# Quad-wide shift transfers, reflected rows copied by GpSimd, and new engine orders behind the first quad of a two-convolution block

## The chip, the cores and the metric

One core of a Trainium2 chip. The metric is the device time of one execution in microseconds (us), the median of several executions; lower is better. PE is TensorE, DVE is VectorE, ACT is ScalarE, POOL is GpSimd and SP is SyncE, which here only issues DMA transfers.

## The reference

```python
# x: (16, 32, 48, 48) float32
def _L0_conv_ref(x, weight, bias):        # 9x9, zero padding 4
    w = _gaussian_kernels(weight, 9)      # normalised rotated Gaussians, (32, 32, 9, 9)
    return conv(x, w, padding=4) + bias
def _L1_conv_ref(x, weight):              # 5x5, reflected padding 2 (written by FFT)
    ...
def _gn(v, G=16, eps=1e-05):              # normalise each image over groups of 2 channels
    ...
x = x + _L0_conv_ref(_gn(x), L0_conv_weight, L0_conv_bias)
x = x + _L1_conv_ref(_gn(x), L1_conv_weight)
```

## The kernel before

The 16 images are 8 pairs, and two pairs make a quad. Layer 1 (the 9x9 convolution) runs by quads on partitions that are (row mod 4, channel), layer 2 (the 5x5) by pairs on partitions that are 2x2 blocks of pixels; both use a Winograd-like transform along the rows, so that each quad has 8 and each pair 6 streams, and every stream is multiplied in float16 as high and low parts. TensorE goes through quad 0, quad 1, pair 0, pair 1, quad 2, pair 2, quad 3 and pairs 3 to 7, in this order. For layer 2, SyncE waits until a quad of `X` is updated by layer 1, then moves a pair into the padded buffer `Z` (`shift`) and the unchanged values to the output (`prefill`); ScalarE normalises `Z` into `P2` (`normalise2`), VectorE makes the streams (`streams2`), ScalarE their high parts and the negated low parts (`high_two`), and a GpSimd transfer adds the rest (`lows2`). There is one `P2` and one set of float32 streams for all pairs. Every engine runs its steps in a fixed order written out by hand, and waits on semaphores between them; the statistics of a quad go through one small TensorE matmul (`stats`), whose place is also fixed.

Of the kernel before, what the change touches and what calls it, by code (L numbers as in the profile page):

```python
# [26 lines left out]
ALU = mybir.AluOpType  # L27
# [10 lines left out]
P = 128  # L38
# [3 lines left out]
IMG = 2  # L42
# [73 lines left out]
ZDMA = 14  # L116
# [22 lines left out]
STATS_AFTER = {("quad", 1, 4): (2, 0), ("quad", 1, 6): (1, 2), ("quad", 2, 0): (1, 3), ("quad", 2, 2): (2, 1),  # L139
               ("quad", 3, 0): (2, 2), ("pair", 4, 2): (2, 3)}  # L140
# [30 lines left out]
def build(nc, x, w0, bias, w1, tables, out):  # L171
    with ExitStack() as ctx:
# [99 lines left out]
        z_loaded = [sem(f"z_loaded{b}") for b in range(2)]  # L272
        prefilled = [sem(f"prefilled{n}") for n in range(NP)]
# [161 lines left out]
        def _(sp):  # L435
# [3 lines left out]
            def shift(n):  # L439

                zf = Z[n % 2]
                sp.wait_ge(out_done[1], 20 * (n // 2 + 1))
                wait(sp, norm_done[2], 2 * IMG * (n - 1))
                done = z_loaded[n % 2]
                for q in range(2):
                    src = pair(n)[:, (1 - q) * PLANE:(2 - q) * PLANE]
                    at, p0 = 1 - q, 2 * q * C
                    body, far = at + U2 * ROW, at + T * ROW
                    sp.dma_start(zf[p0:p0 + 2 * C, body:body + PLANE], src[C:3 * C, :]).then_inc(done, 16)  # L449
                    sp.dma_start(zf[p0 + C:p0 + 2 * C, at:at + PLANE], src[0:C, :]).then_inc(done, 16)  # L450
                    sp.dma_start(zf[p0:p0 + C, at + ROW:at + ROW + PLANE], src[3 * C:P, :]).then_inc(done, 16)  # L451
                    sp.dma_start(zf[p0:p0 + C, at:at + ROW], src[C:2 * C, 0:ROW]).then_inc(done, 16)  # L452
                    sp.dma_start(zf[p0 + C:p0 + 2 * C, far:far + ROW], src[2 * C:3 * C, PLANE - ROW:PLANE]).then_inc(done, 16)  # L453
                    far += U2 * ROW
                    sp.dma_start(zf[p0:p0 + C, far:far + ROW], src[C:2 * C, PLANE - ROW:PLANE]).then_inc(done, 16)  # L455
                    sp.dma_start(zf[p0 + C:p0 + 2 * C, far:far + ROW], src[2 * C:3 * C, 0:ROW]).then_inc(done, 16)  # L456

            def prefill(n):

                sp.wait_ge(out_done[1], 20 * (n // 2 + 1))  # L460
                for q in range(2):
                    for a in range(2):
                        sp.dma_start(dram_pair(out, n)[2 * q * C:2 * (q + 1) * C, a * PLANE:(a + 1) * PLANE],  # L463
                                     pair(n)[2 * a * C:2 * (a + 1) * C, q * PLANE:(q + 1) * PLANE]).then_inc(prefilled[n], 16)
# [27 lines left out]
        def _(dve):  # L492
# [312 lines left out]
            def streams2(n):  # L805

                dve.wait_ge(norm_done[2], 2 * IMG * (n + 1))
                if n == 0:
                    dve.wait_ge(wl2_done, 2)
# [6 lines left out]
                def free(g):  # L816
                    wait(dve, negative_done, 3 * (n - 1) + g + 1)
                    wait(dve, lo2_landed[g], 16 * n)

                free(0)  # L820
                dve.wait_ge(parts2_done, 2 * n + 1)
                tt(s32_2[:, 0, :], alpha2[:, 0, :], alpha2[:, 1, :], ALU.add).then_inc(s_done[2], 1)
                tt(s32_2[:, 1, :], alpha2[:, 0, :], alpha2[:, 1, :], ALU.subtract).then_inc(s_done[2], 1)  # L823
                free(1)
                dve.wait_ge(parts2_done, 2 * n + 2)
                stt(s2_rows(3), deltas(0)[:, 1, :, :], 2.0, deltas(1)[:, 0, :, :], ALU.mult, ALU.add).then_inc(s_done[2], 1)
                stt(s2_rows(4), deltas(0)[:, 1, :, :], -2.0, deltas(1)[:, 0, :, :], ALU.mult, ALU.add).then_inc(s_done[2], 1)
                free(2)
                stt(s32_2[:, 4:6, :].rearrange("p i (t y) -> p i t y", y=ROW2), deltas(0), -4.0, deltas(1), ALU.mult, ALU.add).then_inc(s_done[2], 1)
# [15 lines left out]
            def rows1(qd, g):  # L845
                for which, src, factors in ((0, ps1, EVEN_ROWS), (1, pd1, ODD_ROWS)):
                    dve.wait_ge(mid_done[1], 6 * qd + 2 * g + which + 1)
                    for i in range(3):
                        k = 2 * i + which
                        if g > 0:  # L850
                            dve.wait_ge(out_done[1], 20 * qd + 8 if g == 1 else 20 * qd + 8 + 3 * which + i + 1)
                        stt(out1(qd, k), tiled1(src[:, :]), factors[g][i], out1(qd, k), ALU.mult, ALU.add).then_inc(out_done[1], 1)  # L852
# [36 lines left out]

            def streams1_near(qd):  # L890
                outer_sum1(qd)
                inner1(qd)
                stream1(qd, 1)
                stream1(qd, 2)

            def streams1_ends(qd):
                end_part1(qd, 7)
                end_part1(qd, 0)
                stream1(qd, 7)
                stream1(qd, 0)  # L900

            def streams1_wide(qd):
                first_wide1(qd)
                second_wide1(qd)
                for i in (5, 6, 3, 4):
                    stream1(qd, i)

            def low_halves(n, ks):
                for k in ks:
                    low_half(n, k)  # L910

            def out2(n):
                middle2(n, 0)
                middle2(n, 1)
                rows2(n)
                end2(n, 4)
                end2(n, 5)

            def first_quad():
# [66 lines left out]
                rows1(0, 0)  # L986
                streams1_near(1)
                middle1(0, 1)
                end1(0, 2)
                end1(0, 3)  # L990
                near1(1)
                far1(1)
                rows1(0, 1)
                streams1_ends(1)
                middle1(0, 2)
                rows1(0, 2)
                streams1_wide(1)

            def second_quad():
                layer2_scale()  # L1000
                layer2_sums()
                middle1(1, 0)
                rows1(1, 0)
                end1(1, 2)
                end1(1, 3)
                small_stats(2, 0)
                low_layer2()
                streams2(0)
                small_stats(1, 2)
                middle1(1, 1)  # L1010
                rows1(1, 1)
                streams2(1)
                middle1(1, 2)
                streams1_near(2)
                rows1(1, 2)
                middle2(0, 0)
                near1(2)
                far1(2)
                streams1_ends(2)
                middle2(0, 1)  # L1020
                rows2(0)
                end2(0, 4)
                end2(0, 5)
                streams1_wide(2)
                out2(1)
                small_stats(1, 3)

            def third_quad():

                small_stats(2, 1)  # L1030
                middle1(2, 0)
                rows1(2, 0)
                end1(2, 2)
                end1(2, 3)
                streams2(2)
                middle1(2, 1)
                rows1(2, 1)
                streams1_near(3)
                middle1(2, 2)
                rows1(2, 2)  # L1040
                near1(3)
                far1(3)
                streams1_ends(3)
                out2(2)
                streams1_wide(3)

            def fourth_quad():

                streams2(3)
                small_stats(2, 2)  # L1050
                middle1(3, 0)
                rows1(3, 0)
                streams2(4)
                end1(3, 2)
                end1(3, 3)
                middle1(3, 1)
                rows1(3, 1)
                middle1(3, 2)
                rows1(3, 2)

            def last_steps():
                for i in range(QI):
                    last_plain_sum(i)
                out2(3)
                streams2(5)
                small_stats(2, NQ - 1)
                streams2(6)
                out2(4)
                streams2(7)
                out2(5)  # L1070
                out2(6)
                out2(7)

            first_quad()
            second_quad()
            third_quad()
            fourth_quad()
            last_steps()


        @block.scalar
        def _(act):
# [97 lines left out]
            def highs2(n):  # L1180
# [479 lines left out]
```

## Time and profile before

| | |
|---|---|
| time, median of 3 runs (lowest, highest) | 284.35 us (284.35, 284.6) |
| the profiled execution's own time | 282.84 us |
| its span in the trace | 281.0 us |
| mean granted TensorE clock | 0.906 |
| busy: PE, DVE, ACT, POOL | 226.0, 208.3, 174.5, 43.4 us |
| PE waits, the largest | L1545 for VectorE 10.0, for a low-part transfer 8.6, for ScalarE 8.0; L1465 for ScalarE 6.5 us |

The span in 40 slices of 7.0 us, by the page: a digit is the busy share of a slice in tenths, and PEclk is the granted TensorE clock in tenths of full speed.

```profile
PE   5699999889999595189999997299999934925960
PEld 5377776667788463147787775277777722513740
DVE  5999996999398693799477866796757967509850
ACT  6898899976943639679976174676543267237200
PEclk9999999999999977759999999599999995595896
```

The span is that of the recorded instructions and transfers; the execution's own time lies 1.8 us above it, and the unprofiled median 3.4 us.

### The profile page before, as it was taken

How to read it: one execution, taken by the hardware profiler on the slowest of the kernel's cores; microseconds unless marked ns; L12 is line 12 of the kernel's file. 1: busy time of each engine (PE TensorE's matmuls, PEld its weight loads, DVE VectorE, ACT ScalarE, POOL GpSimd, SP SyncE). 2: the span in 40 equal slices, each digit the busy share in tenths (PEclk: the TensorE clock that was granted, in tenths of full speed). 3: DMA queues.
4: the chain of work that ended last, by engine and by line, in shares of the span. 5: the costliest groups of instructions: out<-in, count | busy, mean ns of one | idle time of the engine just before them, and what ended most of it. 6: DMA issues, size and time to landing. Idle time of an engine off the chain costs nothing. (4 is left out here: it accounts for less than half of the span.)

```text
span 281.0 us, 4982 instructions
## 1 busy us (share of the span) xinstructions
PE 226.0 (80%) x1768; PEld 169.0 (60%) x1768; DVE 208.3 (74%) x456; ACT 174.5 (62%) x337; POOL 43.4 (15%) x54
## 2 busy tenths in 40 slices
PE   5699999889999595189999997299999934925960
PEld 5377776667788463147787775277777722513740
DVE  5999996999398693799477866796757967509850
ACT  6898899976943639679976174676543267237200
POOL 1000000411200303002301211132210130402310
PEclk9999999999999977759999999599999995595896
DMA  7940122222584335049971622799340398931955
GB/s 214 407 165 3 47 68 66 48 28 30 115 161 121 46 40 64 5 86 155 225 146 27 68 28 61 139 203 147 65 50 4 86 192 172 128 75 20 135 86 84
DMA packets 18984, 28.15 MB, mean 100 GB/s; under 512 B 5904, under 2 KB 12688, under 8 KB 18960
## 3 DMA queue, kind: packets, MB, share of 16 engines
q0 software_dynamic: 6720, 10.91, 30.0%
q1 hardware_dynamic: 11808, 16.77, 20.6%
q8 instruction: 14, 0.23, 0.3%
q10 hardware_dynamic: 432, 0.15, 0.3%
q14 instruction: 10, 0.08, 0.1%
HBM read 5.51 MB, written 9.44 MB: 53 GB/s over the span
## 5 line engine op out<-in xcount | busy, mean ns | idle before, releaser
L1522 PE MATMUL banks<-hi,whl 128*128 128x368 f16 (+2 forms) x320 | 90.1, 323 | 0.5 <-ACT hi L1162 0.5
L1529 PE MATMUL banks<-hi,whl 128*128 128x184 f16 (+2 forms) x512 | 76.1, 247 | 1.0 <-DMA whl<-work 1.0
L1529 PEld LDWEIGHTS banks<-hi,whl 128*128 128x128 f16 x512 | 49.0, 99 | 18.3 <-DMA whl<-work 1.3
L1522 PE MATMUL banks<-lo,whl 128*128 128x368 f16 (+2 forms) x160 | 47.2, 321 | 1.7 <-DMA lo<-s 1.1
L1545 PE MATMUL banks<-hi,wh 128*128 128x288 f16 x144 | 30.7, 329 | 22.0 <-DVE pd L868 10.0
L1103 ACT ACTIVATE junk<-X 128x576 bf16<-128x576 f32 x58 | 39.4, 680 | 2.7 <-DVE X L852 1.0
L1529 PE MATMUL banks<-lo,whl 128*128 128x184 f16 (+2 forms) x256 | 37.7, 245 | 0.0
L1545 PE MATMUL banks<-lo,wh 128*128 128x288 f16 x144 | 30.8, 330 | 8.6 <-DMA lo<-w2f 8.6
L1545 PEld LDWEIGHTS banks<-hi,wh 128*128 128x128 f16 x144 | 14.7, 109 | 31.3 <-DVE pd L868 11.4
L1417 POOL DMA_DIRECT2D lo<-w2f x24 | 20.5, 854 | 83.3 <-ACT lo L1178 83.3
L1522 PEld LDWEIGHTS banks<-hi,whl 128*128 128x128 f16 x320 | 31.1, 100 | 3.2 <-issue 0.8
L1177 ACT CAST hi<-w2f 128x624 f16<-128x624 f32 x24 | 16.8, 701 | 25.6 <-DVE w2f L823 25.6
L1545 PE MATMUL banks<-hi,wl 128*128 128x288 f16 x144 | 30.4, 326 | 0.0
L1529 PEld LDWEIGHTS banks<-lo,whl 128*128 128x128 f16 x256 | 24.3, 98 | 8.2
L1545 PEld LDWEIGHTS banks<-lo,wh 128*128 128x128 f16 x144 | 15.8, 111 | 15.4 <-DMA lo<-w2f 9.2
L1169 ACT CAST hi<-s 128x768 f16<-128x768 f32 x12 | 9.9, 825 | 22.3 <-issue 22.3
L1150 ACT ACTIVATE work<-work,gof,gsc 128x676 f32<-128x676 f32 x16 | 14.4, 948 | 13.9 <-issue 9.8
L1410 POOL DMA_DIRECT2D lo<-s x12 | 11.5, 960 | 61.1 <-ACT lo L1170 61.1
L1545 PEld LDWEIGHTS banks<-hi,wl 128*128 128x128 f16 x144 | 15.8, 110 | 6.3
L1136 ACT ACTIVATE P<-X,gof,gsc 128x336 f32<-128x336 f32 x30 | 17.6, 656 | 1.1 <-DVE gof L708 1.1
L852 DVE SCALAR_TENSOR_TENSOR X<-pd,X 128x384 f32<-128x384 f32 x36 | 18.1, 559 | 0.0
L852 DVE SCALAR_TENSOR_TENSOR X<-ps,X 128x384 f32<-128x384 f32 x36 | 18.1, 558 | 0.0
(156 smaller groups left out, 346.7 us busy)
## 6 DMA issues: line engine op xcount, KB each, us to landing
X<-in_x SPq DMA_DIRECT2D x8, 576.0 KB, 9.8
out<-X SPq DMA_DIRECT2D x32, 144.0 KB, 3.7
out<-work POOLq DMA_DIRECT2D x8, 576.0 KB, 6.3
lo<-w2f POOLq DMA_DIRECT2D x24, 156.0 KB, 3.7
lo<-s POOLq DMA_DIRECT2D x12, 192.0 KB, 4.4
work<-X SPq DMA_DIRECT2D x16, 144.0 KB, 2.7
work<-X SPq DMA_DIRECT2D x32, 72.0 KB, 2.4
whl<-work SPq DMA_DIRECT2D x24, 64.0 KB, 2.0
```

The lines of the kernel that those rows point to most:

```text
L852: stt(out1(qd, k), tiled1(src[:, :]), factors[g][i], out1(qd, k), ALU.mult, ALU.add).then_inc(out_done[1], 1)
L1103: nc.scalar.activation(waste, image(n, m), function, accum_out=sums[c][:, col:col + 1]).then_inc(sums_done[c], 1)
L1136: ins = nc.scalar.activation(dst, src, ACT.Identity, bias=gof[1][:, i:i + 1], scale=gsc[1][:, i:i + 1])
L1150: nc.scalar.activation(dst[:, :, m, :], src, ACT.Identity, bias=gof[2][:, i:i + 1], scale=gsc[2][:, i:i + 1]).then_inc(norm_done[2], 1)
L1169: nc.scalar.copy(hi[1][:, at, :], s32_1[:, at, :]).then_inc(hi_done[1], 2)
L1177: nc.scalar.copy(hi[2][:, b, at, :], s32_2[:, at, :]).then_inc(hi_done[2], 1)
L1410: pool.dma_start(lo[1][:, at, :], s32_1[:, at, :], accum_op=ALU.add).then_inc(lo1_landed[g], 16)
L1417: pool.dma_start(lo[2][:, b, at, :], s32_2[:, at, :], accum_op=ALU.add).then_inc(lo2_landed[g], 16)
L1522: ins = nc.tensor.matmul(dst.rearrange("p h q r x -> p (h q r) x")[:, :, o0:o1], weights, src[:, :, o0 + dx // 2:o1 + dx // 2], start=begi ...
L1529: ins = nc.tensor.matmul(dst[:, :, q, :, o0:o1], weights, src[:, :, 1 - q, :, o0 + e:o1 + e], start=False, stop=ends and q == 1)
L1545: ins = nc.tensor.matmul(dst, wbuf[2][:, k, a * P:(a + 1) * P], src[:, :, a:a + HW], start=(part == 0 and a == 0), stop=(part == 2 and a = ...
```

## The change

`shift` and `prefill` take a whole quad instead of a pair. A quad's shift is six transfers (the 14 of each of its pairs held eight single rows of 6 KB), and a prefill is four transfers per quad. The reflected rows are no longer transferred: GpSimd copies them inside the buffer in four instructions per quad (`halo_rows`), once all six transfers have landed. `normalise2` waits for those copies. The next quad's shift waits for both pairs of the quad before to be normalised. Behind the first quad, the orders of VectorE, ScalarE and GpSimd are new and in finer steps (`streams2` is split into `parts2` and three `stream2`, `rows1` into halves, `normalise1` and `channel_sums` into single images), and four of the `stats` matmuls stand at later or earlier places. TensorE's order of quads and pairs, and the arithmetic, stay.

```diff
-ZDMA = 14
+ZDMA = 6
-STATS_AFTER = {("quad", 1, 4): (2, 0), ("quad", 1, 6): (1, 2), ("quad", 2, 0): (1, 3), ("quad", 2, 2): (2, 1),
-               ("quad", 3, 0): (2, 2), ("pair", 4, 2): (2, 3)}
+STATS_AFTER = {("quad", 1, 3): ("mean",),
+               ("quad", 1, 4): ((2, 0),),
+               ("quad", 1, 6): ((1, 2),),
+               ("quad", 2, 0): ((1, 3),),
+               ("quad", 2, 3): ((2, 1),),
+               ("quad", 3, 2): ((2, 2),),
+               ("pair", 4, 0): ((2, 3),)}
...
-            def shift(n):
...
+            def shift(qd):
+
+                sp.wait_ge(out_done[1], 20 * (qd + 1))
+                wait(sp, norm_done[2], 4 * IMG * qd)
+                quad = X[:, 2 * qd * PAIR:2 * (qd + 1) * PAIR].rearrange("p (n q e) -> p n q e", n=2, q=2)
+                both = work[:, 0:2 * ZAT].rearrange("p (n e) -> p n e", n=2)
                 for q in range(2):
...
+                    src, at, p0 = quad[:, :, 1 - q, :], 1 - q, 2 * q * C
+                    body = at + U2 * ROW
+                    for dst, first, of in ((both[p0:p0 + 2 * C], body, src[C:3 * C]), (both[p0 + C:p0 + 2 * C], at, src[0:C]),
+                                           (both[p0:p0 + C], at + ROW, src[3 * C:P])):
+                        sp.dma_start(dst[:, :, first:first + PLANE], of).then_inc(z_loaded, 16)
...
-            for qd in range(NQ):
-                shift(2 * qd)
-                prefill(2 * qd)
-                prefill(2 * qd + 1)
-                shift(2 * qd + 1)
+            shift(0)
+            prefill(0)
+            shift(1)
+            prefill(1)
+            shift(2)
+            prefill(2)
+            shift(3)
+            prefill(3)
...
             def normalise2(n):
-                act.wait_ge(z_loaded[n % 2], ZDMA * 16 * (n // 2 + 1))
+                act.wait_ge(z_ready, 4 * (qd + 1))
...
+            def halo_rows(qd):
+
+                both = work[:, 0:2 * ZAT].rearrange("p (n e) -> p n e", n=2)
+                pool.wait_ge(z_loaded, ZDMA * 16 * (qd + 1))
+                for q in range(2):
+                    rows = both[:, :, 1 - q:1 - q + 2 * U2 * ROW].rearrange("p n (r y) -> p n r y", y=ROW)
+                    for r in range(2):
+                        at = slice((2 * q + r) * C, (2 * q + r + 1) * C)
+                        last = 2 * U2 - 1
+                        dst, src = ((slice(0, last + 1, last), slice(U2, last, T - 1)) if r == 0 else
+                                    (slice(T, last + 1, U2), slice(last - 1, T, 1 - T)))
+                        nc.gpsimd.tensor_copy(rows[at, :, dst, :], rows[at, :, src, :]).then_inc(z_ready, 1)
...
             # GpSimd, end of its order
+            low2(5, 0)
+            halo_rows(3)
+            low2(5, 1)
...
             # VectorE, the part from the last quad of layer 1 on
-                streams2(4)
...
-            def last_steps():
-                for i in range(QI):
-                    last_plain_sum(i)
-                out2(3)
-                streams2(5)
-                small_stats(2, NQ - 1)
-                streams2(6)
-                out2(4)
-                streams2(7)
-                out2(5)
-                out2(6)
-                out2(7)
+                parts2(5)
+                stream2(5, 0)
+                stream2(5, 1)
                 middle1(3, 2)
+                rows1(3, 2, 0)
+                rows1(3, 2, 1)
+                middle2(3, 0)
+                last_plain_sum(0)
+                last_plain_sum(1)
+                last_plain_sum(2)
+                last_plain_sum(3)
+                middle2(3, 1)
+                small_stats(2, 3)
+                rows2(3)
+                end2(3, 4)
+                end2(3, 5)
+                stream2(5, 2)
+                middle2(4, 0)
+                parts2(6)
+                stream2(6, 0)
+                stream2(6, 1)
+                middle2(4, 1)
...
             # ScalarE, the end of its order
-            reads2(3)
-            channel_sums(2, NQ - 1, range(4), shared=True)
-            highs2(5)
-            standard_deviation(2, NQ - 1)
+            high_two(5, 0)
+            read_m2(3, 1)
+            channel_sums(2, 3, range(0, 1), shared=True)
...
+            standard_deviation(2, 3)
+            read_m2(4, 0)
+            high_two(5, 1)
             normalise2(6)
-            reads2(4)
-            highs2(6)
+            read_m2(4, 1)
+            high_two(5, 2)
+            read_m2(5, 0)
+            high_two(6, 0)
+            high_two(6, 1)
             normalise2(7)
```

## Rows read from the trace of the kernel before

**Rows 1.** Chain that ended last, from 213 us: start, length (us), what.
```profile
214.06 2.44 DVE X L852 x5
...
225.32 0.61 SPq L463
...
233.48 1.81 SPq L449
...
240.53 9.75 issue
250.28 1.81 ACT work L1150 x2
```

**Rows 2.** Timeline of the tail: start, length, engine, line, operation, idle before and its releaser.
```profile
227.58 0.16 DVE L689 COPY mom<-banks 128x8 f32<-128x8 f32 x1
...
234.46 1.45 DVE L814 TENSOR_TENSOR arg<-work 128x1248 f32<-128x1248 f32 x1
```

**Rows 3.** Waits of TensorE over the span: instruction, releaser, total us, times, longest us.
```profile
PE banks L1465 <- ACT junk L1103: 6.5, 1, 6.5
```

More of the change, by code:

```diff
@@ L271, in build @@
         stage_loaded = sem("stage_loaded")
-        z_loaded = [sem(f"z_loaded{b}") for b in range(2)]
-        prefilled = [sem(f"prefilled{n}") for n in range(NP)]
+        z_loaded = sem("z_loaded")
+        z_ready = sem("z_ready")
+        prefilled = [sem(f"prefilled{n}") for n in range(NQ)]
         stored = [sem(f"stored{b}") for b in range(2)]
@@ L437, in load @@
                 sp.dma_start(pair(n), dram_pair(x, n)).then_inc(x_loaded[n], 16)
-            def shift(n):
[L441 to L444, printed above, removed]
-                for q in range(2):
[L446 to L456, printed above, removed]
@@ L461, in prefill @@
+            def prefill(qd):
+                sp.wait_ge(out_done[1], 20 * (qd + 1))
+                at = slice(2 * qd * PAIR, 2 * (qd + 1) * PAIR)
+                dst = out[:, at].rearrange("p (n a e) -> p n a e", n=2, a=2)
+                src = X[:, at].rearrange("p (n q e) -> p n q e", n=2, q=2)
                 for q in range(2):
                     for a in range(2):
-                        sp.dma_start(dram_pair(out, n)[2 * q * C:2 * (q + 1) * C, a * PLANE:(a + 1) * PLANE],
-                                     pair(n)[2 * a * C:2 * (a + 1) * C, q * PLANE:(q + 1) * PLANE]).then_inc(prefilled[n], 16)
+                        sp.dma_start(dst[2 * q * C:2 * (q + 1) * C, :, a, :], src[2 * a * C:2 * (a + 1) * C, :, q, :]).then_inc(prefilled[qd], 16)
@@ L814, in streams2, with stream2 @@
                 tt(delta2, halves[:, :, ROW2:U2 * ROW2], halves[:, :, 0:T * ROW2], ALU.subtract).then_inc(parts2_done, 1)
[L816 to L829, printed above, removed]
+            def stream2(n, g):
+                if n == 0:
+                    dve.wait_ge(wl2_done, 2)
+                wait(dve, negative_done, 3 * (n - 1) + g + 1)
+                wait(dve, lo2_landed[g], 16 * n)
+                dve.wait_ge(parts2_done, 2 * n + (1 if g == 0 else 2))
+                if g == 0:
+                    tt(s32_2[:, 0, :], alpha2[:, 0, :], alpha2[:, 1, :], ALU.add).then_inc(s_done[2], 1)
+                    tt(s32_2[:, 1, :], alpha2[:, 0, :], alpha2[:, 1, :], ALU.subtract).then_inc(s_done[2], 1)
+                elif g == 1:
+                    stt(s2_rows(3), deltas(0)[:, 1, :, :], 2.0, deltas(1)[:, 0, :, :], ALU.mult, ALU.add).then_inc(s_done[2], 1)
+                    stt(s2_rows(4), deltas(0)[:, 1, :, :], -2.0, deltas(1)[:, 0, :, :], ALU.mult, ALU.add).then_inc(s_done[2], 1)
+                else:
+                    stt(s32_2[:, 4:6, :].rearrange("p i (t y) -> p i t y", y=ROW2), deltas(0), -4.0, deltas(1), ALU.mult, ALU.add).then_inc(s_done[2], 1)
             def product1(qd, k):
@@ L843, in middle1, with rows1 @@
                 stt(pd1[:, :], product1(qd, k), -f, mb1[:, :], ALU.mult, ALU.add).then_inc(mid_done[1], 1)
[L845 to L852, printed above, removed]
+            def rows1(qd, g, which):
+                src, factors = ((ps1, EVEN_ROWS), (pd1, ODD_ROWS))[which]
+                dve.wait_ge(mid_done[1], 6 * qd + 2 * g + which + 1)
+                for i in range(3):
+                    k = 2 * i + which
+                    if g > 0:
+                        dve.wait_ge(out_done[1], 20 * qd + 8 if g == 1 else 20 * qd + 8 + 3 * which + i + 1)
+                    stt(out1(qd, k), tiled1(src[:, :]), factors[g][i], out1(qd, k), ALU.mult, ALU.add).then_inc(out_done[1], 1)
             def end1(qd, k):
@@ L985, in first_quad, with later_steps @@
                 low_kernel(6)
-                rows1(0, 0)
-                streams1_near(1)
+            def later_steps():
+                rows1(0, 0, 0)
+                outer_sum1(1)
+                inner1(1)
+                stream1(1, 1)
+                stream1(1, 2)
+                near1(1)
+                rows1(0, 0, 1)
+                far1(1)
+                end1(0, 2)
+                end_part1(1, 7)
+                end_part1(1, 0)
+                stream1(1, 7)
+                stream1(1, 0)
@@ L1000, in second_quad @@
+                rows1(0, 2, 1)
+                second_wide1(1)
+                middle1(1, 0)
+                rows1(1, 0, 0)
+                stream1(1, 3)
+                rows1(1, 0, 1)
                 layer2_scale()
+                stream1(1, 4)
                 layer2_sums()
-                middle1(1, 0)
-                rows1(1, 0)
+                small_stats(2, 0)
                 end1(1, 2)
                 end1(1, 3)
-                small_stats(2, 0)
                 low_layer2()
-                streams2(0)
@@ L1009, in second_quad @@
-                small_stats(1, 2)
-                middle1(1, 1)
-                rows1(1, 1)
-                streams2(1)
+                parts2(0)
+                stream2(0, 0)
+                middle1(1, 1)
+                stream2(0, 1)
+                stream2(0, 2)
+                small_stats(1, 2)
+                rows1(1, 1, 0)
+                parts2(1)
+                stream2(1, 0)
+                rows1(1, 1, 1)
+                stream2(1, 1)
                 middle1(1, 2)
-                streams1_near(2)
@@ L1015, in second_quad @@
-                rows1(1, 2)
+                stream2(1, 2)
+                outer_sum1(2)
                 middle2(0, 0)
-                near1(2)
-                far1(2)
-                streams1_ends(2)
+                inner1(2)
+                stream1(2, 1)
+                stream1(2, 2)
                 middle2(0, 1)
@@ L1022, in second_quad @@
                 end2(0, 4)
+                near1(2)
                 end2(0, 5)
-                streams1_wide(2)
-                out2(1)
-                small_stats(1, 3)
-            def third_quad():
+                far1(2)
+                end_part1(2, 7)
+                rows1(1, 2, 0)
+                end_part1(2, 0)
+                stream1(2, 7)
+                stream1(2, 0)
+                rows1(1, 2, 1)
+                first_wide1(2)
+                stream1(2, 5)
+                middle2(1, 0)
@@ L1030, in third_quad @@
+                stream1(2, 6)
+                second_wide1(2)
+                small_stats(1, 3)
+                stream1(2, 3)
+                middle2(1, 1)
+                stream1(2, 4)
+                middle1(2, 0)
+                rows1(2, 0, 0)
+                rows2(1)
                 small_stats(2, 1)
-                middle1(2, 0)
-                rows1(2, 0)
+                end2(1, 4)
+                rows1(2, 0, 1)
+                end2(1, 5)
                 end1(2, 2)
                 end1(2, 3)
-                streams2(2)
+                parts2(2)
@@ L1036, in third_quad @@
+                stream2(2, 0)
+                outer_sum1(3)
+                stream2(2, 1)
+                inner1(3)
+                stream2(2, 2)
+                stream1(3, 1)
+                stream1(3, 2)
                 middle1(2, 1)
[L1037 to L1040, printed above, removed]
+                rows1(2, 1, 0)
                 near1(3)
                 far1(3)
-                streams1_ends(3)
-                out2(2)
@@ L1045, in third_quad @@
-                streams1_wide(3)
-            def fourth_quad():
-                streams2(3)
+                end_part1(3, 7)
+                end_part1(3, 0)
+                rows1(2, 1, 1)
+                first_wide1(3)
+                middle1(2, 2)
+                rows1(2, 2, 0)
+                rows1(2, 2, 1)
+                stream1(3, 7)
+                stream1(3, 0)
+                parts2(3)
+                stream1(3, 5)
+                middle2(2, 0)
+                middle2(2, 1)
@@ L1050, in fourth_quad @@
+                second_wide1(3)
+                stream2(3, 0)
+                stream2(3, 1)
+                stream1(3, 6)
+                rows2(2)
+                stream1(3, 3)
+                middle1(3, 0)
+                stream2(3, 2)
+                stream1(3, 4)
+                end2(2, 4)
                 small_stats(2, 2)
-                middle1(3, 0)
-                rows1(3, 0)
-                streams2(4)
+                rows1(3, 0, 0)
+                end2(2, 5)
+                rows1(3, 0, 1)
@@ new lines, in later_steps @@
+                end2(3, 5)
[5 more added lines that the diff above has]
+                middle2(4, 1)
+                rows2(4)
+                end2(4, 4)
+                end2(4, 5)
+                stream2(6, 2)
+                middle2(5, 0)
+                parts2(7)
+                stream2(7, 0)
+                stream2(7, 1)
+                middle2(5, 1)
+                rows2(5)
@@ L1074, in _ @@
+                end2(5, 4)
+                end2(5, 5)
+                stream2(7, 2)
+                middle2(6, 0)
+                middle2(6, 1)
+                rows2(6)
+                end2(6, 4)
+                end2(6, 5)
+                middle2(7, 0)
+                middle2(7, 1)
+                rows2(7)
+                end2(7, 4)
+                end2(7, 5)
             first_quad()
[L1075 to L1078, printed above, removed]
+            later_steps()
@@ L1178, in high_two @@
                 nc.scalar.mul(lo[2][:, b, at, :], s32_2[:, at, :], -1.0).then_inc(negative_done, 1)
-            def highs2(n):
-                for g in range(3):
-                    high_two(n, g)
             def read_m1(qd, g):
@@ L1301, in _ @@
             turn_kernel(6, wh)
-            normalise1(1, range(1))
+            normalise1(1, range(0, 1))
+            normalise1(1, range(1, 2))
+            normalise1(1, range(2, 3))
             turn_kernel(6, wl)
-            normalise1(1, range(1, QI - 1))
+            high_two1(1, 0)
+            channel_sums(1, 2, range(0, 1))
             read_m1(0, 1)
-            channel_sums(1, 2, range(2))
-            high_two1(1, 0)
+            channel_sums(1, 2, range(1, 2))
+            high_two1(1, 1)
@@ L1308, in _ @@
             read_m1(0, 2)
-            channel_sums(1, 2, range(2, 4))
-            high_two1(1, 1)
+            channel_sums(1, 2, range(2, 3))
+            channel_sums(1, 2, range(3, 4))
+            read_m1(1, 0)
+            high_two1(1, 2)
             layer2_magnitude()
-            channel_sums(2, 0, range(2))
-            high_two1(1, 2)
+            channel_sums(2, 0, range(0, 1))
+            channel_sums(2, 0, range(1, 2))
+            channel_sums(2, 0, range(2, 3))
+            channel_sums(2, 0, range(3, 4))
@@ L1329, in _ @@
+            high_two(0, 1)
+            normalise1(2, range(0, 1))
+            high_two(0, 2)
+            normalise1(2, range(1, 2))
+            normalise1(2, range(2, 3))
+            high_two(1, 0)
+            normalise1(2, range(3, 4))
+            high_two(1, 1)
             read_m2(0, 0)
+            high_two(1, 2)
+            read_m2(0, 1)
+            channel_sums(1, 3, range(0, 1))
             high_two1(2, 0)
-            channel_sums(1, 3, range(1))
-            read_m2(0, 1)
+            read_m2(1, 0)
@@ L1345, in _ @@
             read_m1(2, 0)
-            normalise1(3, range(2))
+            high_two1(2, 2)
+            channel_sums(2, 1, range(2, 3))
+            channel_sums(2, 1, range(3, 4))
+            normalise1(3, range(0, 1))
             standard_deviation(2, 1)
+            high_two1(2, 3)
             normalise2(2)
-            normalise1(3, range(2, 4))
-            highs2(2)
             read_m1(2, 1)
+            normalise1(3, range(1, 2))
+            normalise1(3, range(2, 3))
+            normalise1(3, range(3, 4))
@@ L1365, in _ @@
-            normalise2(4)
-            highs2(4)
+            channel_sums(2, 2, range(0, 1))
+            channel_sums(2, 2, range(1, 2))
+            channel_sums(2, 2, range(2, 3))
+            read_m1(3, 0)
+            channel_sums(2, 2, range(3, 4))
+            high_two1(3, 2)
+            high_two(3, 0)
+            standard_deviation(2, 2)
+            high_two(3, 1)
+            high_two(3, 2)
+            normalise2(4)
+            high_two1(3, 3)
             read_m1(3, 1)
+            high_two(4, 0)
@@ L1384, in _ @@
+            normalise2(7)
+            high_two(6, 2)
+            read_m2(5, 1)
+            high_two(7, 0)
+            read_m2(6, 0)
+            high_two(7, 1)
+            read_m2(6, 1)
+            high_two(7, 2)
+            read_m2(7, 0)
+            read_m2(7, 1)
         @block.gpsimd
@@ L1424, in _ @@
             normalise_last(1)
-            lows1(1, range(4))
-            lows2(0)
-            lows2(1)
-            lows1(2, range(2))
-            store(0)
-            lows1(2, range(2, 4))
-            store(1)
-            lows2(2)
-            lows1(3, range(2))
+            low1(1, 0)
+            low1(1, 1)
+            low1(1, 2)
+            halo_rows(0)
+            low1(1, 3)
+            low2(0, 0)
+            low2(0, 1)
+            low2(0, 2)
+            low2(1, 0)
+            low2(1, 1)
+            low2(1, 2)
+            low1(2, 0)
+            store(0)
+            low1(2, 1)
+            halo_rows(1)
+            low1(2, 2)
+            low1(2, 3)
+            low2(2, 0)
+            low2(2, 1)
+            low2(2, 2)
+            store(1)
+            low1(3, 0)
+            low1(3, 1)
+            low1(3, 2)
+            low2(3, 0)
+            halo_rows(2)
+            low2(3, 1)
+            low2(3, 2)
+            low1(3, 3)
+            low2(4, 0)
+            low2(4, 1)
+            low2(4, 2)
             store(2)
-            lows1(3, range(2, 4))
-            lows2(3)
-            lows2(4)
+            low2(5, 0)
+            halo_rows(3)
+            low2(5, 1)
             store(3)
-            lows2(5)
-            lows2(6)
+            low2(5, 2)
+            low2(6, 0)
+            low2(6, 1)
             store(4)
-            lows2(7)
+            low2(6, 2)
+            low2(7, 0)
+            low2(7, 1)
             store(5)
+            low2(7, 2)
             store(6)
@@ L1622, in _ @@
                         layer2(n, k)
-                    if (kind, n, k) == ("quad", 1, 3):
-                        weight_mean()
-                    if (kind, n, k) in STATS_AFTER:
-                        stats(*STATS_AFTER[kind, n, k])
+                    for what in STATS_AFTER.get((kind, n, k), ()):
+                        if what == "mean":
+                            weight_mean()
+                        else:
+                            stats(*what)
 def kernel(x, L0_conv_weight, L0_conv_bias, L1_conv_weight):
```

118 lines of the change are left out of this document (40 added, 78 removed).

## The prediction

> The span is set by TensorE's supply, not by its work. The last update of X ends at 216.50, and SyncE's queue then issues one transfer after another: the first pair's shift, eight prefills from 225.32, and the last pair's shift only from 233.48. The last pair's normalisation starts at 250.28, after 9.75 us in which ScalarE only waits [rows 1]. Its other condition, P2 read by the stream preparation of the pair before, was met at 235.91 (234.46 and 1.45) [rows 2]. The change issues six transfers for both pairs at once, ahead of the prefills, so about 14.4 us of wait (250.28 less 235.91) lie on the path and should go.
>
> The last statistics, too, reach VectorE earlier: their copy at 227.58 stands behind a whole pair's streams [rows 2]; I give the new order 4 us there. Further up, TensorE stops 6.5 us at the statistics matmul that stands after the first stream of the last quad [rows 3]; two streams later that wait should mostly vanish, and I count 4 us of it.
>
> Against this: the first pair now waits for both pairs' larger transfers and four GpSimd copies behind a low-part transfer in GpSimd's order; VectorE becomes the limit of the last pairs once normalisation is early; and a fixed fine order can put a step ahead of a late input. I allow 5.4 us. Sum: 284.35 - 14.4 - 4 - 4 + 5.4, so 267 us.
>
> The strongest way to the other side: the finer orders make TensorE wait in the middle stages, where it now runs at full clock, each stop also lowering the granted clock; with 16 us of such stops beyond the allowance and the statistics' gains lost, the time would be near 291 us.
>
> I predict 267 us, with 8 in 10 between 257 and 277. Chances: faster by over 0.2% 0.93, within 0.2% 0.01, slower by over 0.2% 0.06.

## The result, and the profile after

The change makes the kernel 43 us faster, far below the range of the prediction.

| | before | after |
|---|---|---|
| time, median (lowest, highest) of the runs taken side by side | 284.48 us (284.35, 284.89) | 241.46 us (241.16, 241.82) |
| ratio, 95% interval | | 0.8486 (0.8471 to 0.8501) |
| span in the trace | 281.0 us | 239.7 us |
| mean granted TensorE clock | 0.906 | 0.975 |
| busy: PE, DVE, ACT, POOL | 226.0, 208.3, 174.5, 43.4 us | 215.2, 207.8, 174.6, 51.1 us |

VectorE and ScalarE have the same work as before. TensorE has the same 1768 matmuls and is 10.8 us shorter at them, which is clock. The page of after, the span in 40 slices of 6.0 us:

```profile
PE   4899999986999998799999999999999999589920
DVE  4989999689998898999995989999979897699940
ACT  5888898976879669999784985398985263896400
PEclk9999999999999999799999999999999999979995
```

The holes of before in TensorE's row (slices 13, 15, 16, 25, 32, 33, 35 and 36, counted from 0) are gone but for a short one near the end (slice 34). TensorE goes through its stages in the same order in both kernels, so its timeline gives a table by stage (start of a stage to start of the next, us; the sums of its waits are from the same rows, busy time and clock from the view by windows):

| stage | before | after | difference | waits, before and after | clock, before and after |
|---|---|---|---|---|---|
| to the end of quad 1 | 94.4 | 93.8 | -0.6 | | |
| pairs 0 and 1 | 33.8 | 18.0 | -15.8 | 13.7, 2.6 | 0.75, 0.91 |
| quad 2 and pair 2 | 41.5 | 42.0 | +0.5 | 0, 0.2 | 1.00, 1.00 |
| quad 3 | 42.8 | 34.6 | -8.2 | 6.5, 0 | 0.92, 1.00 |
| pairs 3 to 7 | 59.2 | 42.4 | -16.8 | 17.0, 5.5 | 0.80, 0.96 |
| last VectorE steps and store | 9.4 | 8.9 | -0.5 | | |

The differences add to 41.4 us, those of the spans to 41.3. The two views by windows, of before and then of after, have the stages in question as rows. After a stretch's start, end and length come the busy times of PE, its weight loads (PEld), DVE, ACT and POOL, each with its number of instructions, then PEclk, the DMA share and GB/s (PEclk is the granted clock: 1.00 is the level of 2.4 GHz, and a mean between 0.5 and 1 mixes it with that of 1.2 GHz):

```profile
94.40:128.10 33.70, 20.04 (x109) 12.29 (x109) 25.18 (x54) 24.34 (x47) 7.28 (x9) 0.75 0.38 54
...
169.70:212.50 42.80, 36.31 (x316) 28.44 (x315) 29.07 (x62) 25.31 (x47) 8.96 (x10) 0.92 0.64 109
212.50:271.60 59.10, 42.15 (x273) 28.75 (x271) 40.80 (x90) 25.13 (x45) 11.16 (x13) 0.80 0.62 107
```
```profile
93.80:111.80 18.00, 15.39 (x110) 11.22 (x109) 17.62 (x37) 17.79 (x35) 6.28 (x8) 0.91 0.56 65
...
153.90:188.40 34.50, 34.50 (x316) 27.40 (x315) 30.75 (x65) 25.34 (x47) 10.41 (x14) 1.00 0.63 113
188.40:230.80 42.40, 36.75 (x274) 26.65 (x271) 37.39 (x85) 25.07 (x45) 12.75 (x17) 0.96 0.93 158
```

Each gain is waits plus clock: for pairs 0 and 1 the waits fall by 11.1 us and TensorE's busy time by 4.7 us (20.04 less 15.39), for the last pairs by 11.4 and 5.4 us. A stretch of a window can be 0.1 us off the table's stage, whose bounds are rounded there.

The chain of after around the last update of `X`, which answers to [rows 1]:

```profile
190.93 1.50 DVE X L856 x3
192.45 0.65 SPq L456
...
197.28 1.55 DMA work<-X
...
199.46 3.84 issue
203.30 1.81 ACT work L1213 x2
```

and from the timeline of after the first statistics step of the last quad and pair 6's stream preparation, which answer to [rows 2], with pair 7's normalisation:

```profile
196.68 0.16 DVE L694 COPY mom<-banks 128x8 f32<-128x8 f32 x1
...
206.66 1.45 DVE L817 TENSOR_TENSOR arg<-work 128x1248 f32<-128x1248 f32 x1
...
211.41 1.79 ACT L1213 ACTIVATE work<-work,gof,gsc 128x676 f32<-128x676 f32 x2
```

Pair 7's normalisation starts at 211.41, 19.0 us behind the end of `X` (192.43); before it was 33.8 us (250.28 less 216.50). It has no idle time ahead of it. Pair 6's is now what waits: 3.84 us, until GpSimd has copied the reflected rows. In TensorE's waits of after, the one of [rows 3] (6.5 us at the statistics matmul, for ScalarE) is gone; the largest are

```profile
PE banks L1670 <- DMA lo<-w2f: 5.7, 4, 2.6
PE banks L1724 <- DMA tab<-in_tables: 3.0, 1, 3.0
PE banks L1670 <- DVE work L872: 2.5, 1, 2.5
```

### The profile page after: what moved, and what is told of

Read it like the earlier page. It is cut to its first block, busy times and chain, and to the rows that moved or that the text cites. A ratio compares the mean times of both kernels' runs of the same rounds, so it can differ in the third digit from the quotient of the medians.

```text
span 239.7 us, 4908 instructions
## 1 busy us (share of the span) xinstructions
PE 215.2 (90%) x1768; PEld 165.8 (69%) x1768; DVE 207.8 (87%) x456; ACT 174.6 (73%) x337; POOL 51.1 (21%) x70
## 4 chain that ended last, share of the span: by engine, by line
PE 38%; DVE 11%; DMA 8%; issue 8%; ACT 7%; SPq 3%; POOLq 0%; DVEq 0%; ACTq 0%
PE banks L1647 19%; PE banks L1654 15%; PE banks L1670 4%; DMA lo<-w2f 4%; DMA lo<-s 3%; ACT work L1213 2%; SPq L456 2%; DVE work L880 2%; DVE X L856 1%; ACT hi L1240 1%; ACT lo L1241 1%; DVE arg L814 1%; DVE work L886 1%; DMA whl<-work 1%; ACT P L1199 1%
## 5 line engine op out<-in xcount | busy, mean ns | idle before, releaser
L1654 PE MATMUL banks<-hi,whl 128*128 128x184 f16 (+2 forms) x512 | 75.3, 245 | 1.9 <-DMA whl<-work 1.9
L1654 PEld LDWEIGHTS banks<-hi,whl 128*128 128x128 f16 x512 | 48.5, 98 | 18.8 <-DMA whl<-work 2.2
L1647 PEld LDWEIGHTS banks<-hi,whl 128*128 128x128 f16 x320 | 30.8, 99 | 3.1 <-issue 0.8
L1670 PE MATMUL banks<-lo,wh 128*128 128x288 f16 x144 | 26.8, 296 | 5.7 <-DMA lo<-w2f 5.7
L1654 PEld LDWEIGHTS banks<-lo,whl 128*128 128x128 f16 x256 | 24.3, 98 | 8.2
L1670 PE MATMUL banks<-hi,wh 128*128 128x288 f16 x144 | 27.4, 301 | 2.6 <-DVE work L872 2.5
L1670 PE MATMUL banks<-hi,wl 128*128 128x288 f16 x144 | 27.3, 301 | 0.0
L1670 PEld LDWEIGHTS banks<-lo,wh 128*128 128x128 f16 x144 | 14.1, 100 | 11.3 <-DMA lo<-w2f 6.9
L1213 ACT ACTIVATE work<-work,gof,gsc 128x676 f32<-128x676 f32 x16 | 14.4, 946 | 6.2 <-issue 3.8
L1670 PEld LDWEIGHTS banks<-hi,wl 128*128 128x128 f16 x144 | 14.7, 102 | 4.8
L856 DVE SCALAR_TENSOR_TENSOR X<-pd,X 128x384 f32<-128x384 f32 x36 | 17.9, 551 | 0.0
L1647 PEld LDWEIGHTS banks<-lo,whl 128*128 128x128 f16 x160 | 15.5, 98 | 2.7 <-DVE lo L808 0.8
```

What stands on the lines that cost most here:

```text
L1213: nc.scalar.activation(dst[:, :, m, :], src, ACT.Identity, bias=gof[2][:, i:i + 1], scale=gsc[2][:, i:i + 1]).then_inc(norm_done[2], 1)
L1647: ins = nc.tensor.matmul(dst.rearrange("p h q r x -> p (h q r) x")[:, :, o0:o1], weights, src[:, :, o0 + dx // 2:o1 + dx // 2], start=begi ...
L1654: ins = nc.tensor.matmul(dst[:, :, q, :, o0:o1], weights, src[:, :, 1 - q, :, o0 + e:o1 + e], start=False, stop=ends and q == 1)
L1670: ins = nc.tensor.matmul(dst, wbuf[2][:, k, a * P:(a + 1) * P], src[:, :, a:a + HW], start=(part == 0 and a == 0), stop=(part == 2 and a = ...
```

## The experiments

The change has two parts that can be parted: the transfers (six and four per quad, with GpSimd's copies) and the orders. All runs were timed beside the kernel before.

| run | median, us | ratio (95%) |
|---|---|---|
| new transfers alone | 274.3 | 0.9654 (0.9613 to 0.9695) |
| new orders alone | 265.68 | 0.9351 (0.9282 to 0.9421) |
| new transfers, new orders up to pair 1 | 260.91 | 0.9180 (0.9136 to 0.9224) |
| the change, old statistics places | 251.8 | 0.8848 (0.8801 to 0.8894) |
| before, shifts ahead of prefills | 273.32 | 0.9632 (0.9571 to 0.9694) |
| new orders, old transfers, shifts ahead | 252.64 | 0.8923 (0.8863 to 0.8983) |
| before, first bank read ahead | 282.51 | 0.9950 (0.9913 to 0.9986) |
| before, all of pair 0's bank reads ahead | 282.67 | 0.9948 (0.9920 to 0.9976) |

### The new transfers alone

```diff
 # in the kernel before: shift(qd), prefill(qd) and normalise2's wait as in the change, and in GpSimd's old order
             lows1(1, range(4))
+            halo_rows(0)
...
             store(3)
+            halo_rows(3)
             lows2(5)
```

> The kernel before with the new transfers alone: six shift transfers and four prefills per quad, GpSimd's copies of the reflected rows put into its old order; the orders of VectorE, ScalarE and the statistics' places are those of before. Theory (the transfer queue sets only the last pairs, the orders set the rest): the last pair's normalisation starts about 240.5 instead of 250.28 us, since ScalarE's old order then stands ahead of it; 10 to 13 us less, about 273 us, and nothing changes before 200 us. Rival 1 (the queue is what delayed all stages): 25 us or more less, below 260 us. Rival 2 (the transfers bring nothing without the orders): 282 to 285 us.

Measured: 274.3 us, 10.2 less than the 284.5 beside it. The theory holds, and both rivals fall: TensorE reaches quad 3's end in the same time as before but for a 2 us later start of the first quad in this profile, and pairs 3 to 7 take 47.8 us instead of 59.2. Pair 7 is normalised at 242.49, 24.0 us behind the end of `X` instead of 33.8, and right behind pair 6's high parts, as ScalarE's old order has it. The new transfers do nothing for the first three stages.

### The new orders alone

The kernel after with `shift(n)`, `prefill(n)` and SyncE's order of before, and without `halo_rows`.

> The kernel after with the old transfers: 14 per pair, issued as pair, eight prefills, pair, without GpSimd's copies; all the new orders and statistics' places are kept. Theory: the stages up to the end of the last quad keep their gain (about 25 us), and the last pair waits for its transfers as before, so 254 to 260 us. Rival 1 (queue behind everything): 270 us or more. Rival 2 (orders alone do it): 241 to 245 us.

Measured: 265.68 us, 5.7 us above the top of the theory's range. The orders keep 34.6 us in quad 3, but only 16.3 us instead of some 25 are gained by its end, and they lose at two places. TensorE waits 6.3 us for pair 0's first high part, since ScalarE's new order normalises pair 1 ahead of it, and pair 1's rows still come behind eight prefills. In the last stage, which takes 57.5 us instead of 42.4, ScalarE stands still ahead of both normalisations, by this run's waits of ScalarE from 196 to 250 us:

```profile
ACT work L1213 <- issue: 14.7, 2, 10.5
```

Apart, the two parts bring 10.2 and 18.8 us; together 43.0. The other 14 us exist only with both.

### The new orders up to pair 1

The kernel after, with each engine's new order kept up to `rows1(1, 2, 1)` on VectorE, `read_m2(1, 1)` on ScalarE and `store(0)` on GpSimd; behind that the remaining steps in the order of before, and the three later statistics matmuls at their old places.

> New transfers, and the new orders of VectorE, ScalarE and GpSimd only up to TensorE's pair 1; behind that the old orders, and the old places of the statistics. Theory: the stage of pairs 0 and 1 takes 18 us instead of 34 us on TensorE and the later stages are as in the run with the transfers alone, so 15 to 16 us less than that run, about 257 us. Rival (the new early order only pays with the new order behind it, since VectorE's work is merely pushed back): quad 2 becomes longer and less than 8 us is left, 265 us or more.

Measured: 260.91 us, 13.4 less than the new transfers alone, short of the forecast of 15 to 16 and well above the rival's 8. Pairs 0 and 1 take 17.9 us on TensorE, as in the kernel after, 15.6 less than with the transfers alone. Of these some 5 are given back, as the rival has it: quad 2 is 1.8 us longer, and in quad 3, 3.1 us longer, the stop at the statistics matmul grows from 6.5 to 8.9 us. Another 2.9 us stand ahead of pair 0, 1.9 of them since the first quad began later in the profile of the transfers alone, so the new orders of this stage are worth 11 to 13 us. The statistics matmul's stop:

```profile
PE banks L1590 <- ACT junk L1166: 9.8, 2, 8.9
```

The new orders behind pair 1, with the statistics' places, are worth the other 19.4 us (260.91 less 241.46), if the parts are put in in this order.

### The old places of the statistics

```diff
-               ("quad", 2, 3): ((2, 1),),
-               ("quad", 3, 2): ((2, 2),),
-               ("pair", 4, 0): ((2, 3),)}
+               ("quad", 2, 2): ((2, 1),),
+               ("quad", 3, 0): ((2, 2),),
+               ("pair", 4, 2): ((2, 3),)}
```

> The kernel after with three statistics matmuls back at their old places: (2,1) after stream 2 instead of 3 of quad 2, (2,2) after stream 0 instead of 2 of the last quad, (2,3) after stream 2 instead of 0 of pair 4. Theory (TensorE sets quad 3): the sums of (2,2) are done at 164.1 us and stream 0 at about 158.2 us, so TensorE stops about 6 us, and the time is 247 to 249 us. Rival (VectorE sets the pace there and TensorE's stop is absorbed): 241 to 243 us.

Measured: 251.8 us, 10.3 more than the change and above both ranges. TensorE stops 5.2 us in quad 3, which takes 41.7 us instead of 34.6 (part of it is the clock, 0.83 from 165 to 175 us against 1.00), and 1.1 us in quad 2. The first quad, which this edit doesn't touch, began 1.8 us later in this profile. The two profiled executions are 11.2 us apart, 9.4 without that start. The theory's mechanism holds, its size was low (5.5 to 7.5 us forecast), and the rival (VectorE sets the pace) falls.

```profile
PE banks L1590 <- ACT junk L1166: 6.3, 2, 5.2
```

### The shifts ahead of the prefills, in the kernel before

```diff
             for qd in range(NQ):
                 shift(2 * qd)
+                shift(2 * qd + 1)
                 prefill(2 * qd)
                 prefill(2 * qd + 1)
-                shift(2 * qd + 1)
```

> The kernel before, with SyncE's order alone changed: both pairs' shifts of a quad are issued ahead of its eight prefills; still 14 transfers per pair and no GpSimd copies. Theory (the last pair's place in the queue is what its wait comes from): its last shift transfer is issued about 8 us sooner, the normalisation then follows at about 240.5 us, and the time is that of the new transfers alone, 273 to 276 us. Rival (the number of transfers and the rows of 6 KB are what counts): 280 us or more.

Measured: 273.32 us, no different from the new transfers (274.3). With the old orders, one moved line gives all that six transfers and GpSimd's copies give, to the 2 us by which the first quad's start differs in the two profiles. Pair 7 is normalised at 241.89, again right behind pair 6's high parts: in both runs ScalarE's old order sets that time, so they can't show what still earlier transfers would bring.

### The same with the new orders

The run of the new orders alone, with both shifts ahead of the prefills.

> The kernel after with the old 14 transfers per pair and no GpSimd copies, as in the run of the new orders alone (265.7 us), but with both pairs' shifts ahead of the eight prefills. Theory (the 24 us between that run and the change come from the second pair's place in the queue): 28 transfers at 0.64 us put the second pair's data about 20.5 us behind the start of its shift, for the last pair 2 us after ScalarE is ready for it in the kernel after, and for pair 1 2 us as well; 243 to 247 us. Rival (the number of transfers and the single rows matter once the orders are new): 252 us or more.

Measured: 252.64 us, between both: the place in the queue gives 13.0 of the 24.2 us between the new orders alone and the change, fewer transfers, with GpSimd's copies in place of the reflected rows' transfers, the other 11.2. Neither the theory's range nor the place alone holds, and the rival's half is true. The theory had overlooked pair 6. With the new orders its statistics come early, and its own 14 transfers, issued from 193.44 to 204.48, are then the last thing it waits for; the two rows are its normalisation in this run and, in the second fence, in the kernel after (`X` was complete 1 us later in this run):

```profile
209.02 1.80 ACT L1213 ACTIVATE work<-work,gof,gsc 128x676 f32<-128x676 f32 x2 [8.57 <-issue]
```
```profile
203.30 1.80 ACT L1213 ACTIVATE work<-work,gof,gsc 128x676 f32<-128x676 f32 x2 [3.84 <-issue]
```

TensorE waits 5.6 us there, and pairs 3 to 7 take 51.1 us instead of 42.4.

### The first read of pair 0's banks ahead

```diff
 # VectorE, in the kernel before
                 middle1(1, 2)
-                streams1_near(2)
                 rows1(1, 2)
                 middle2(0, 0)
+                streams1_near(2)
 # ScalarE
             highs2(1)
-            normalise1(2, range(4))
             read_m2(0, 0)
+            normalise1(2, range(4))
```

> The kernel before, with two steps moved in the stage of pairs 0 and 1 and nothing else: ScalarE's first read of pair 0's banks stands ahead of quad 2's normalisation, and VectorE's first read of them, with quad 1's last rows, ahead of quad 2's first streams. Theory (late reads hold the PSUM banks, and TensorE waits 2.35 and 4.97 us for them): both waits go, with some microseconds at the low clock, so 275 to 278 us, and the stage of pairs 0 and 1 takes 24 to 27 us instead of 34. Rival (the engines have that much work to do there in any order, and TensorE waits as long elsewhere): 282 us or more.

Measured: 282.51 us; the theory falls as a forecast of time, and the stage takes 31.3 us, not 24 to 27. What stood ahead of the first reads in the kernel before, on ScalarE (L1136 is quad 2's normalisation, L1195 the read) and on VectorE (which first waits for that normalisation; L868 is its read):

```profile
109.21 4.56 ACT L1136 ACTIVATE P<-X,gof,gsc 128x336 f32<-128x336 f32 x8
113.67 0.57 ACT L1195 ACTIVATE mb<-banks,bias,osc 128x288 f32<-128x288 f32 x1
```
```profile
113.80 0.96 DVE L724 TENSOR_TENSOR partU<-P 128x768 f32<-128x768 f32 x1 [5.88 <-ACT P L1136]
...
119.64 0.51 DVE L868 SCALAR_TENSOR_TENSOR ps<-banks,osc,mb 128x288 f32<-128x288 f32 x1
```

TensorE's waits, of the stage before and then of this run (7.1 us of the second are quad 3's statistics matmul, behind this stage), show what the edit did:

```profile
PE banks L1545 <- DVE pd L868: 5.0, 1, 5.0
PE banks L1545 <- DVE pd L843: 3.0, 1, 3.0
PE banks L1545 <- DMA lo<-w2f: 3.0, 1, 3.0
PE banks L1545 <- ACT mb L1195: 2.3, 1, 2.3
```
```profile
PE banks L1545 <- ACT mb L1195: 7.9, 1, 7.9
PE banks L1465 <- ACT junk L1103: 7.1, 1, 7.1
PE banks L1545 <- DMA lo<-w2f: 3.4, 2, 3.1
PE banks L1545 <- DVE pd L843: 2.9, 1, 2.9
```

Two waits, of 5.0 and 2.3 us, became one of 7.9 us: ScalarE's second read of pair 0's banks stood behind `high_two1(2, 0)`, which waits for quad 2's streams.

### All reads of pair 0's banks ahead

```diff
 # VectorE, in the kernel before
                 middle1(1, 2)
-                streams1_near(2)
                 rows1(1, 2)
                 middle2(0, 0)
-                near1(2)
-                far1(2)
-                streams1_ends(2)
                 middle2(0, 1)
                 rows2(0)
                 end2(0, 4)
                 end2(0, 5)
+                streams1_near(2)
+                near1(2)
+                far1(2)
+                streams1_ends(2)
 # ScalarE
             highs2(1)
-            normalise1(2, range(4))
             read_m2(0, 0)
+            read_m2(0, 1)
+            normalise1(2, range(4))
             high_two1(2, 0)
             channel_sums(1, 3, range(1))
-            read_m2(0, 1)
```

> The kernel before, with both of ScalarE's reads of pair 0's banks ahead of quad 2's normalisation, and all of VectorE's steps that read them (with quad 1's last rows) ahead of quad 2's first streams. With the first read alone moved, TensorE's waits of 2.35 and 4.97 us went, and one of 7.9 us came for the second read, which stood behind high parts of quad 2 on ScalarE. Theory (in-order reads that stand behind quad 2's preparation hold pair 0's banks): this wait goes too, TensorE keeps the waits of 3.0 and 3.0 us, the stage of pairs 0 and 1 takes 23 to 26 us instead of 34, and the time is 274 to 278 us. Rival (the engines' work is the limit, and quad 2's streams, made later, stop TensorE in their place): 281 us or more.

Measured: 282.67 us. The stage does what the theory says, the time does what the rival says. The windows of this run:

```profile
94.40:118.90 24.50, 17.31 (x109) 11.60 (x108) 21.85 (x49) 16.63 (x30) 5.09 (x6) 0.86 0.45 66
118.90:159.20 40.30, 35.43 (x317) 27.60 (x318) 27.45 (x66) 30.12 (x63) 8.17 (x9) 1.00 0.65 108
166.10:212.10 46.00, 37.50 (x317) 29.12 (x315) 31.01 (x65) 25.38 (x48) 8.96 (x10) 0.89 0.60 101
```

Pairs 0 and 1 take 24.5 us to the start of quad 2 instead of 33.8, 9.2 us of the 15.8 that the change gains there, so held banks were most of this stage's loss. Quad 2 then takes 40.3 us instead of 34.7, since TensorE waits for its streams (2.1 us for a low part, 1.2 for a high part) and at two statistics matmuls (2.1 and 0.6 us), and quad 3 takes 46.0 instead of 42.8, with 8.5 us at the statistics matmul. At quad 3's end 0.5 us is left of the 9.2. The rest of the path is much as before, and so is the time, but for 1 us (282.67 against 283.7 beside it).

## Why the prediction was wrong

The prediction was 267 us with a range from 257 to 277, and the kernel took 241.46 us, 25.5 us less. The direction and three mechanisms were right; the sum lacked its second largest term, and charged a cost that did not come.

- The main cause of the 43 us is that TensorE no longer stands still for other engines' in-order steps: its waits fell by 11.1 us in the stage of pairs 0 and 1, by 6.5 in quad 3 and by 11.4 in pairs 3 to 7, 29 us in all, and its busy time fell by 10.8 us (226.0 to 215.2) for the same 1768 matmuls, with the granted clock at 0.975 instead of 0.906.
- The prediction counted 14.4 us of wait for pair 7's transfers as gone, and that was right. The normalisation of pair 7 starts 19.0 us behind the end of `X` instead of 33.8, and nothing is waited for ahead of it. With the new transfers alone the time was 274.3 us, 10.2 less, and that normalisation started 24.0 us behind the end of `X`, right behind pair 6's high parts; the new orders brought the other 5 us. The cause is the pair's place in SyncE's queue: with nothing changed in the kernel before but both pairs' shifts issued ahead of the prefills, it took 273.32 us.
- The prediction counted another 4 us for the last statistics reaching VectorE earlier. That was right in kind, and together with the 14.4 us (18.4) slightly too much: the last stage, pairs 3 to 7, is 16.8 us shorter. The last quad's scale is ready 8 us sooner after the end of `X`, but pair 6 is normalised only 3.7 us sooner (10.9 instead of 14.6 us behind it), since it then waits 3.84 us for transfers and GpSimd's copies.
- Of the 6.5 us at the statistics matmul in quad 3 it let 4 go, and that was mis-sized. All 6.5 went, and 1.8 us of busy time at the low clock with them: quad 3 is 8.2 us shorter. With three of the statistics matmuls put back at their old places in the kernel after, and nothing else, it took 251.8 us, 10.3 more, and TensorE stopped 5.2 us in quad 3 again; up to 1.8 us of that may be a later start of the first quad.
- The step that failed is the sum's missing term: it had nothing for the stage of pairs 0 and 1, where 15.8 of the 41.3 us of span come from. The page of before hinted at it: slices 13, 15 and 16 of TensorE's row (counted from 0) had gaps, and its clock was low in 14 to 17. The prediction has TensorE at full clock in the middle stages; that was so in quad 2 and pair 2 (1.00), but not in pairs 0 and 1 (0.75) and not in all of quad 3 (0.92). By the trace VectorE was busy for 25.2 of this stage's 33.7 us, and TensorE waited 13.7 us in it: 2.3 and 5.0 us for ScalarE's and VectorE's first reads of pair 0's results, 3.0 for VectorE's read of quad 1's last results and 3.0 for a low-part transfer. The first two reads stood behind the normalisation and the first streams of quad 2, and held the banks. With both reads and all others of pair 0's banks put ahead in the kernel before, the stage was 9.2 us shorter. With new transfers, and the new orders only up to this stage, the kernel took 260.91 us, 13.4 less than with the transfers alone (some 2 us of it a later start of the first quad in that profile), and the stage 17.9 us as in the kernel after.
- A local cure of this stage was worth almost nothing by itself. In the run with all reads of pair 0's banks ahead the time was 282.67 us, as quad 2's streams and the statistics of the next quads then came too late, and 0.5 us of the 9.2 was left at the end of quad 3. So a prediction by stage has to ask of each saved microsecond which fixed wait comes next; here the change moved those too.
- The 5.4 us for new waits were wrong. Those that came, 3.84 us on ScalarE for the copies, lie inside the shorter stages, and VectorE, busy for 87% of the span, stops TensorE for 2.5 us in the last stage.
- The terms together: 15.8 us for the stage that had none, 4.2 us more in quad 3 and 5.4 us of allowance not needed, less 1.6 us counted too much in the last stage, are 23.8 of the 25.5 us.
- The sum also had no term for the parts needing each other. Old transfers under the new orders gave 265.68 us, new transfers under the old orders 274.3 us: 18.8 and 10.2 us apart, 43.0 together. With the old transfers the new orders ran ahead of the data: TensorE waited 6.3 us for pair 0's first high part, as ScalarE waited for pair 1's transfers ahead of it, and ScalarE stood still 14.7 us ahead of the last two normalisations. With both pairs' shifts ahead of the prefills the new orders took 252.64 us; the last 11.2 us came only with fewer transfers and GpSimd's copies.

Not tried: which single step of the new orders behind pair 1 is worth most of the rest of their 19.4 us (260.91 less 241.46), beside the three statistics matmuls, and the change with the reflected rows still transferred, which would part the number of transfers from the copies.

## What to carry to other kernels

Where engines run fixed orders, make the table by stage before the sum: for each stage the waits of the bottleneck engine, its clock, and what ends the waits, not only for the stage that ends last. TensorE can't fill a bank again before its last reader is done, so a cheap read that stands behind a long or waiting step of another stage can stop TensorE for much of that step (a read of 0.6 us behind a normalisation of 4.6 us cost 2.3 us here, and the one behind the streams 5.0 us); put such reads first, and then look where the next fixed wait (a statistics matmul, a queue) gives the time back. Before a queue's transfers are made fewer, try to put the urgent ones first: one moved line gave 11 us under the old orders and 13 under the new, and fewer transfers, with the copies, gave nothing clear under the old orders and another 11 us under the new, whose consumer comes earlier.

## What the runs showed of the hardware

The number of transfers counts where SyncE issues one after another: in the kernel before, a shift transfer of one row (6 KB) took 0.59 us of its queue in the median, like one of 144 KB. L449 issues those of 144 KB and L452 single rows; the numbers are the shortest, median and longest in ns, and in the second fence the median time from issue to landing in us.

```profile
L449 SPq DMA_DIRECT2D work<-X x16: 503/592/1810, 68.6 to 240.7; - x16
L452 SPq DMA_DIRECT2D work<-X x16: 590/594/2191, 70.5 to 242.9; - x16
```
```profile
work<-X SPq DMA_DIRECT2D x16, 144.0 KB, 2.7
work<-X SPq DMA_DIRECT2D x64, 6.0 KB, 2.2
```

The Trainium skill, "DMA: Bandwidth & Descriptors", section "Rules for kernel authors", asks to coalesce small transfers, since below 64 KB one pays mostly overhead. The rows agree: a 6 KB transfer landed 2.2 us after its issue, one 24 times as large after 2.7 us.

GpSimd's four copies for a quad took 1.5 us in one place and 4.3 us in another, with the same operands. In the run of the new transfers alone, first where VectorE had stood still for 4.54 us, then where it was busy:

```profile
78.54 1.54 POOL L1417 COPY work<-work 32x192 f32<-32x192 f32 x4 [0.59 <-DMA work<-X]
...
78.91 0.16 DVE L638 TENSOR_SCALAR wclamp<-banks 128x1 f32<-128x1 f32 x1 [4.54 <-PE banks L1504]
```
```profile
225.94 1.46 DVE L814 TENSOR_TENSOR arg<-work 128x1248 f32<-128x1248 f32 x1
226.79 4.33 POOL L1417 COPY work<-work 32x192 f32<-32x192 f32 x4
227.31 0.48 DVE L822 TENSOR_TENSOR w2f<-arg 128x312 f32<-128x312 f32 x1
...
228.88 0.81 DVE L829 SCALAR_TENSOR_TENSOR w2f<-arg 128x624 f32<-128x624 f32 x1
```

The median copy took 344 ns, the longest 3104 ns. That one is the first of the second group: it starts at 226.79, inside L814, and ends at 229.89, 0.2 us behind L829, the last of six VectorE instructions that follow each other without a gap and have both inputs in SBUF. The Trainium skill, "SBUF — State Buffer", section "Who interferes with whom", says that a VectorE instruction with two SBUF inputs contends with a GpSimd instruction that reads SBUF, by an exclusive lock. The two places agree with it, though no run here took VectorE's work away to show it.
